# Layer-0 experts in units of two blocks, with paired selector matmuls and the routing moved

**Profile.** One profiled execution on the slowest core, in us unless ns is written; L12 is line 12 of the kernel. 1 busy time (PEld: TensorE's weight loads), 2 busy tenths in 40 slices (PEclk: granted clock), 3 DMA queues, 4 the chain that ended last, 5 costly groups with the idle time before them and its releaser, 6 DMA issues. The chain is left out here.

```text
span 1036.3 us, 18790 instructions
## 1 busy us (share of the span) xinstructions
PE 787.0 (76%) x6193; PEld 539.6 (52%) x6201; DVE 591.0 (57%) x1294; ACT 402.6 (39%) x719; POOL 345.4 (33%) x297
## 2 busy tenths in 40 slices
PE   6927469966999999946999985724204999999991
PEld 5616335643333333323777754613202999999991
DVE  2263646645666665563999983474631555555552
ACT  1221124433545454434777753421121333333330
POOL 4020220001232322232667572047771333333331
PEclk9965569976989999976999996955556999999996
DMA  9210013310000000003544440030161011110106
GB/s 273 72 35 22 0 22 45 47 13 0 1 1 1 1 1 1 0 1 44 78 59 66 61 61 0 0 121 27 39 198 27 22 27 28 27 26 24 27 15 127
DMA packets 134722, 42.45 MB, mean 41 GB/s; under 512 B 119022, under 2 KB 130414, under 8 KB 134638
## 3 DMA queue, kind: packets, MB, share of 16 engines
q1 hardware_dynamic: 123950, 34.29, 17.5%
q0 software_dynamic: 4608, 4.79, 1.4%
q10 hardware_dynamic: 6096, 2.47, 1.0%
HBM read 22.05 MB, written 7.96 MB: 29 GB/s over the span
## 5 line engine op out<-in xcount | busy, mean ns | idle before, releaser
L1302 POOL DMA_INDIRECT outs<-x_yg,x_yid x80 | 76.5, 957 | 158.7 <-DVE x_yg L1403 146.5
L1362 PE MATMUL PS<-w,x_hid 128*128 x960 | 126.0, 270 | 0.6 <-DVE x_xs L1392 0.6
L1316 ACT ACTIVATE x_sil<-PS 128x512 f32<-128x512 f32 x120 | 71.7, 597 | 131.7 <-PE PS L1348 131.5
L1362 PEld LDWEIGHTS PS<-w,x_hid 128*128 128x128 f32 x960 | 119.4, 191 | 4.4 <-issue 0.8
L1347 PE MATMUL PS<-x_xs,whi 128*128 128x256 f16 x440 | 103.1, 274 | 1.0 <-DVE x_xs L1392 1.0
L1774 POOL TENSOR_TENSOR d_hwo<-d_tq,d_wb 128x512 f32<-128x512 f32 (+1 forms) x40 | 51.9, 1297 | 152.8 <-ACT d_wb L1727 99.0
L1348 PE MATMUL PS<-x_xs,wlo 128*128 128x256 f16 x440 | 102.7, 273 | 0.0
L1653 DVE TENSOR_TENSOR d_tq<-d_sil,PS 128x512 f32<-128x512 f32 (+2 forms) x88 | 60.4, 686 | 71.0 <-ACT d_sil L1719 64.6
L1411 DVE TENSOR_TENSOR x_hid<-x_sil,PS 128x512 f32<-128x512 f32 x80 | 55.1, 688 | 67.2 <-ACT x_sil L1316 67.1
L1719 ACT ACTIVATE d_sil<-PS 128x512 f32<-128x512 f32 (+2 forms) x88 | 52.6, 598 | 86.8 <-PE PS L1489 86.7
L1101 POOL DMA_INDIRECT rows<-ROW,r_pos x64 | 67.9, 1061 | 26.4 <-issue 18.6
(11 more groups left out here) (309 smaller groups left out, 1622.6 us busy)
## 6 DMA issues: line engine op xcount, KB each, us to landing
KB<-in_w SPq DMA_DIRECT2D x8, 704.0 KB, 5.3
KB<-e_kq SPq DMA_DIRECT2D x72, 64.0 KB, 2.8
VBE<-e_vs SPq DMA_DIRECT2D x36, 128.0 KB, 3.7
IM<-in_x SPq DMA_DIRECT2D x8, 512.0 KB, 11.0
x_xt<-rows SPq DMA_DIRECT2D x41, 66.0 KB, 2.0
KB<-c_kq SPq DMA_DIRECT2D x64, 32.0 KB, 2.1
KB<-outs SPq DMA_DIRECT2D x8, 256.0 KB, 4.9
w<-in_w SPq DMA_DIRECT2D x1, 1536.0 KB, 8.1
```

The costliest lines, as they stand in the source:

```text
L1302: nc.gpsimd.indirect_dma_start(out=out_dram, out_offset=bass.IndirectOffsetOnAxis(ap=yid[:, a, b:b + 1], axis=0), in_=yg[:, a, b, :], in_o ...
L1316: nc.scalar.activation(sil[:, q % PAIRS], PS[:, 2 * (q % PAIRS), :], ACT.Silu, scale=1.0 / WSCALE).then_inc(sil_ok, 1)
L1362: last = nc.tensor.matmul(PS[:, outputs(n), b * C:(b + 1) * C], hid_t[0:rows, q % PAIRS, v * ETOK + b * P:v * ETOK + (b + 1) * P], w2[0:ro ...
```

**Timings so far.**

| | before |
|---|---|
| time, median of 3 runs (lowest to highest) | 1038.2 us (1033.95 to 1043.81) |
| the profiled execution: time, span | 1038.08 us, 1036.3 us |
| layer-0 experts' loop, first up to last down | 249.1 to 445 us |
| 330 to 350 us: TensorE, VectorE, ScalarE, GpSimd busy; granted clock | 17.48, 13.99, 10.60, 5.08 us; 1.00 |
| 350 to 370 us: the same | 20.00, 13.23, 10.94, 7.55 us; 1.00 |
| 290 to 310 us: the same | 19.90, 10.64, 8.40, 6.71 us; 0.83 |
| VectorE, one gate or weighting of 128 x 512 | 0.69 us |
| VectorE, one small routing operation of 128 x 64 | 0.22 us |

**Reference program.**

```python
        flat = _rmsnorm(x, ln2_w).reshape(-1, Cx)
        probs = jax.nn.softmax(flat @ router_w.T, axis=-1)
        tp, ti = jax.lax.top_k(probs, TOPK)
        tp = tp / (jnp.sum(tp, axis=-1, keepdims=True) + 1e-09)
        weights = jnp.sum(tp[..., None] * jax.nn.one_hot(ti, NE, dtype=flat.dtype), axis=1)
        out = jnp.zeros_like(flat)
        for e in range(NE):
            hh = jax.nn.silu(flat @ w1[e].T) * (flat @ w3[e].T)
            out = out + weights[:, e:e + 1] * (hh @ w2[e].T)
        return x + out.reshape(Bx, Tx, Cx)
```

**Modification.** The loop runs by units of two blocks (v = 0 and 1, an even and an odd block), six to a group of tokens, the last with one block; 48 units instead of 88 steps. The transposed routing weights are held twice, at partitions 0 to 15 and 64 to 79, and so are the selectors; the two selector matmuls of a unit read different row groups and write banks 4 and 5, between the two blocks' up projections, behind one wait for each bank. The first up matmul of a block now waits for silu to have read its bank, the second for the gate. The steps of routing are placed anew, one to a unit as a rule, and the norm (square, variance, power, scale) of a pair of groups two pairs ahead. Two semaphore waits of `fold` that guard the shared bank are changed with that. Down comes two units later instead of three steps.

```diff
-        SEL0 = tile(top, "SEL0", [2 * NE, ALL0], F16)
+        SEL0 = tile(top, "SEL0", [C + 2 * NE, ALL0], F16)
...
-            LAG = 3
-            K = 2 * NB0
-            NS = NG * NB0
+            LAG = 2
+            UG = (NB0 + 1) // 2
+            NU = NG * UG
+            LEFT = 64
...
-                wh = tile(ctx, "d_wh", [P, PT, 2, NE], F16)
-                wT = tile(ctx, "d_wT", [2 * NE, 2, PT * P], F16)
+                wh = tile(ctx, "d_wh", [P, PT, LEFT + 2 * NE], F16)
+                wT = tile(ctx, "d_wT", [LEFT + 2 * NE, 2, PT * P], F16)
...
+                def blocks(u):
+
+                    g, m = divmod(u, UG)
+                    return [(v, 2 * m + v, u if v == 0 else g * (NB0 - UG) + m) for v in range(2) if 2 * m + v < NB0]
...
+                    def up(u, v, j, i):
+                        g = u // UG
                         at, rows = BLOCKS0[j]
                         tok = slice(g % 2 * GTOK, (g % 2 + 1) * GTOK)
-                        if j == 0:
+                        if v == 0 and u % UG == 0:
                             pe.wait_ge(xs_ok, g + 1)
-                        if s >= 2:
-                            pe.wait_ge(t_ok, s - 1)
-                        for bank, col, ok in ((s % 2, at, up1_mm), (2 + s % 2, ALL0 + at, up3_mm)):
+                        for bank, col, free, ok in ((v, at, sil_ok[v], up1_mm[v]), (2 + v, ALL0 + at, t_ok[v], up3_mm[v])):
+                            if i >= 1:
+                                pe.wait_ge(free, i)
                             nc.tensor.matmul(PS[0:rows, bank, :], WHI0[:, col:col + rows], xs[:, g // 2 % 2, tok], start=True, stop=False)
                             nc.tensor.matmul(PS[0:rows, bank, :], WLO0[:, col:col + rows], xs[:, g // 2 % 2, tok],
                                              start=False, stop=True).then_inc(ok, 1)
-                        if j == 0:
+
+                    def spread(u):
+
+                        g = u // UG
+                        tok = slice(g % 2 * GTOK, (g % 2 + 1) * GTOK)
+                        if u % UG == 0:
                             pe.wait_ge(wT_ok, g + 1)
-                        if s >= 2 and (s - 2) % NB0 % 2 == 0:
-                            pe.wait_ge(hwe_ok, evens(s - 2) + 1)
-                        elif s >= 2:
-                            pe.wait_ge(wb_ok, odds(s - 2) + 1)
-                        nc.tensor.matmul(PS[0:rows, 4 + s % 2, :], SEL0[:, at:at + rows], wT[:, g // 2 % 2, tok], start=True, stop=True)\
-                            .then_inc(wb_mm, 1)
-
-                    def down(s):
-
-                        g, j = divmod(s, NB0)
-                        if j % 2 == 0 and j < NB0 - 1:
-                            return
-                        m = j // 2
+                        if u >= 1:
+                            pe.wait_ge(hwe_ok, u)
+                        if ahead(u, 1) >= 1:
+                            pe.wait_ge(wb_ok, ahead(u, 1))
+                        for v, j, i in blocks(u):
+                            at, rows = BLOCKS0[j]
+                            k0 = v * LEFT
+                            last = nc.tensor.matmul(PS[0:rows, 4 + v, :], SEL0[k0:k0 + 2 * NE, at:at + rows], wT[k0:k0 + 2 * NE, g // 2 % 2, tok],
+                                                    start=True, stop=True)
+                        last.then_inc(wb_mm, 1)
...
-                        if g % 2 == 0 and g // 2 + 1 < NP:
-                            pe.wait_ge(shift_ok, g // 2 + 2)
-                        elif g % 2 == 1 and g // 2 + 1 < NP:
-                            pe.wait_ge(wT_ok, g + 3)
+                        if g % 2 == 1 and g // 2 + 2 <= NP - 1:
+                            pe.wait_ge(shift_ok, g // 2 + 3)
+                        elif g % 2 == 0 and g // 2 + 1 < NP:
+                            pe.wait_ge(wT_ok, g + 4)
...
-                    for s in range(NS + LAG):
-                        p, at = in_pair(s)
-                        if s < NS:
-                            up(s)
-                        if at == 4 and p > 0:
+                    for u in range(NU + LAG):
+                        p, at = divmod(u, 2 * UG)
+                        if u < NU:
+                            for v, j, i in blocks(u):
+                                up(u, v, j, i)
+                                if v == 0:
+                                    spread(u)
+                        if p + 1 < NP:
+                            if at in (0, 1):
+                                turn(p + 1, at)
+                            if at == 2:
+                                logits(p + 1)
+                            if at in (7, 8):
+                                weights(p + 1, at - 7)
+                        if at == 3 and p > 0:
                             fold(2 * p - 1)
-                        if at == 15:
+                        if at == 9:
                             fold(2 * p)
-                        if p + 1 < NP:
-                            if at in (7, 9):
-                                turn(p + 1, (at - 7) // 2)
-                            if at == 11:
-                                logits(p + 1)
-                            if at in (18, 20):
-                                weights(p + 1, (at - 18) // 2)
-                        if s >= LAG:
-                            down(s - LAG)
+                        if u >= LAG:
+                            down(u - LAG)
...
+                    def gate(v, j, i):
+
+                        rows = BLOCKS0[j][1]
+                        dve.wait_ge(sil_ok[v], i + 1)
+                        dve.wait_ge(up3_mm[v], i + 1)
+                        if v == 1 and i >= 2:
+                            dve.wait_ge(hwo_ok, i - 1)
+                        tt(tq[0:rows, v, i % 2], sil[0:rows, v], PS[0:rows, 2 + v, :], ALU.mult).then_inc(t_ok[v], 1)
+
+                    def weigh(j, u):
+                        rows = BLOCKS0[j][1]
+                        dve.wait_ge(t_ok[0], u + 1)
+                        dve.wait_ge(wb_mm, u + 1)
+                        if u >= 3:
+                            dve.wait_ge(dn_mm, u - 2)
+                        tt(hwe[0:rows, u % 3], tq[0:rows, 0, u % 2], PS[0:rows, 4, :], ALU.mult).then_inc(hwe_ok, 1)
...
-                    for s in range(NS):
-                        p, at = in_pair(s)
-                        gate(s)
-                        if s % NB0 % 2 == 0:
-                            weigh(s)
-                        if at == 5 and p > 0:
-                            add(2 * p - 1)
-                        if at == 16:
-                            add(2 * p)
+                    for u in range(NU):
+                        p, at = divmod(u, 2 * UG)
+                        for v, j, i in blocks(u):
+                            gate(v, j, i)
+                            if v == 0:
+                                weigh(j, u)
                         if p + 1 < NP:
-                            for when, routing in ((1, variance), (4, scale), (12, shift), (13, normal), (14, first), (15, second), (17, share)):
+                            for when, routing in ((3, shift), (4, normal), (5, first), (6, second), (7, share)):
                                 if at == when:
                                     routing(p + 1)
-                            if at in (9, 11):
-                                low(p + 1, (at - 9) // 2)
+                            if at in (2, 3):
+                                low(p + 1, at - 2)
+                        if p + 2 < NP:
+                            if at == 9:
+                                variance(p + 2)
+                            if at == 11:
+                                scale(p + 2)
+                        if at == 4 and p > 0:
+                            add(2 * p - 1)
+                        if at == 10:
+                            add(2 * p)
...
-                    def silu(s):
-                        rows = BLOCKS0[s % NB0][1]
-                        act.wait_ge(up1_mm, s + 1)
-                        nc.scalar.activation(sil[0:rows, s % 2], PS[0:rows, s % 2, :], ACT.Silu, scale=1.0 / WSCALE).then_inc(sil_ok, 1)
-
-                    def spread(s):
-
-                        rows, i = BLOCKS0[s % NB0][1], odds(s)
-                        act.wait_ge(wb_mm, s + 1)
+                        nc.scalar.activation(wT[:, p % 2, hf * GTOK:(hf + 1) * GTOK], PS[0:LEFT + 2 * NE, MISC, :], ACT.Copy).then_inc(wT_ok, 1)
+
+                    def silu(v, j, i):
+                        rows = BLOCKS0[j][1]
+                        act.wait_ge(up1_mm[v], i + 1)
+                        if i >= 1:
+                            act.wait_ge(t_ok[v], i)
+                        nc.scalar.activation(sil[0:rows, v], PS[0:rows, v, :], ACT.Silu, scale=1.0 / WSCALE).then_inc(sil_ok[v], 1)
+
+                    def spread(u, j, i):
+
+                        rows = BLOCKS0[j][1]
+                        act.wait_ge(wb_mm, u + 1)
```

(131 more changed lines are left out.)

1 line of the change is left out of this document (removed).

**Predicted.** TensorE, busy nearly all the time in the layer-0 experts (about 196 of 1036 us), was taken to set the end there. Terms -16 - 8 + 37 = +13 us; forecast 1049 us, 8 times in 10 between 1029 and 1062.

**Effect.** Slower: a run takes 3.7% more time than it did.

The changed kernel takes 1069.53 us, median of 4 runs (1062.42 to 1073.8), beside 1039.5 us for the kernel before in the same comparison: a ratio of 1.0368 with a 95% interval of 1.0322 to 1.0414. It is slower by 30 us between the medians, beyond the forecast 1049 us and its upper end of 1062 us. Ratios and intervals are reckoned from fast executions alone, so they are not the quotients of the medians printed beside them (here 1.029).

A forecast was written before the change was run, and what follows sets the result against it.

The forecast's parts named there:

- Selectors: In the layer-0 experts' loop, two selectors in two row groups take one 0.40 us slot: 40 pairs, 16 us less.
- Idle time of before: TensorE's idle time in the layer-0 experts before the change, 8 us, taken off as replaced by the new stalls.
- Stalls: TensorE waits for ScalarE or VectorE at routing steps in the layer-0 loop: 22 us plus 15 us, 37 us more.
- 14 steps placed beside their producers: Second turn, logits, second weights, even fold (three pairs of groups each), odd fold (two): 1.6 us stall each, 22 us.
- the first weights: TensorE's first routing weights, perhaps 5 us late behind exponential, table loads and VectorE steps, three times: 15 us.
- The clock: A lower granted clock after TensorE's stalls would add a few us; not in the sum.
- the sum of +13 us: Net change forecast for the layer-0 experts: -16 selectors, -8 replaced idle time, +37 stalls.
- The strongest way to the other side: VectorE and ScalarE ready sooner, half the stalls, saving wins: about 1018 us; faster by over 1% was given 0.22.

**Why the prediction had the direction right and the size wrong.**

The main cause: the change placed nearly all of TensorE's routing steps in the same unit as the ScalarE or VectorE step that they read. TensorE's queue is in order and sets the end there, so it stood still, 39.7 us in the loop instead of 8.1, and the mean granted clock of the loop fell from 0.96 to 0.91. With only the placement put right, units and paired selectors kept, the kernel took 1021.0 us, 1.2% less than before (interval 0.3 to 2.1%); with the old loop of single blocks and only the placement taken over, it took 1059.8 us, 3.0% more (2.0 to 4.0%).

Step by step:

- Selectors: the forecast took 16 us off, one slot of 0.40 us less in each of 40 units. About 12 to 13 us came. With the stalls gone a unit took 3.26 us instead of 3.58, 0.32 us less, because the selector that went was the cheaper of the two, the one ahead of the projection down. TensorE was then busy for 173.7 us in the loop against 188.8 us before; some 3 of these 15.1 us are not selectors but less time at the lower clock, 11.2 us instead of 17.3. With both selectors in one row group TensorE was busy for 7.8 us more again.
- Idle time of before: 8 us were said to be replaced. Right (8.06 us).
- Stalls: 22 us for 14 steps placed beside their producers and 15 us for the first weights behind exponential, best two and share on VectorE; 37 against 39.7 us measured. The sum is near partly by luck. The 14 measured 0.9 to 1.5 us of idle time each, 17.5 us together and not 22; the first weights measured 5.2 us three times, 15.5 us; and 6.7 us were not forecast, above all 1.1 us of waits in the unit after the table loads, three times, and 1.2 us twice at the first down projection of a group, behind its output copy.
- The clock: this step failed. The forecast named "a few us" for a lower clock after stalls and left them out of the sum of +13 us. TensorE spent 40.9 us of the loop at the lower clock instead of 17.3. By the estimate that half of its busy time there is lost, this cost 17.9 us instead of 8.7, some 9 us more. Against the same matmuls with the routing a unit or more behind, busy for 173.7 us and not 186.0, it cost 12.3 us; that kernel spent 11.2 us at the lower clock, and the same estimate gives 12.3 too.

The account of the loop, against the kernel before: idle time +31.7 us where the forecast had +29; selectors -12 to -13 where it had -16; clock +9 to +10 where it had nothing. Idle time is measured, and so is the busy time, -2.8 us, which the other two share; how they share it is an estimate. Together they make the measured 28.8 us instead of 13. The clock is the largest of the three misses. It alone would have moved the sum from 1038.2 + 13 = 1051 us (1049 was forecast) to about 1060 us, still within the range; the selectors carry it past 1062. The median of before was 1.3 us higher in the comparison, and the medians differ by 30.0 us, 1.2 us more than the two loops. That rest can't be put down to the change, nor can the 1.6 us by which the loop started later: with the same code ahead of it, the loop of the old steps started at 249.1 us in one execution and, with only its routing misplaced, at 239.6 us in another.

That the clock term hangs on the idle time, and is not a second effect of units or row groups, was shown by giving TensorE work of no use in the stalls: 117 more matmuls, and the kernel took 1053.5 us instead of 1069.5, with the loop's clock at 0.98 and the other matmuls some 11 us shorter in all. The Trainium skill, "TensorE: Matmul & The Clock Gate", section "What's actually happening", says that the lower clock is the default and that activity releases it; the traces agree as far as the mean goes, with 0.91 granted where 39.7 us of 225.7 were idle and 0.97 where 8.1 of 181.8 were.

A single selector took 0.40 us where matmuls otherwise start 0.22 us apart. Beside this price stands a rule in the Trainium skill, "TensorEngine Tiling (Array Packing)", section "Key Properties": changing the tiling mode drains TensorE, changing the tile does not. The traces agree as far as they go: a matmul of 16 rows among those of 128 costs a gap of about 0.1 us before and after it, and two in a row pay for it once. No run separates this from another cause of the gaps.

The strongest way to the other side, ScalarE and VectorE ready sooner, so that half the stalls appear and the saving wins at about 1018 us, did not happen with the change. The saving won only once the steps were placed apart, at 1021.0 us.

**What to carry to other kernels.**

When steps of a side chain are laid over the units of a loop, place each consumer in the critical engine's queue at least a whole unit behind its producer, not in the same one; the stall otherwise is what the producer's engine has still queued in that unit, and it is paid each time. One unit may still be short: the first weights, placed one unit behind the VectorE step that feeds them, waited 1.64 us each time. Coarser units may make this worse, since all steps within one unit count as "the same"; that was not tested apart, as more steps stood beside their producers in the units (31.7 us of new idle time) than when the old loop of single blocks took over the placement (15.8 us).

When a forecast holds tens of us of new idle time on TensorE, put the clock into the sum. Its price per us of new idle time was no constant: about 0.3 us for the change against the kernel before (9 for 31.7), 0.39 us for it against the same kernel with the routing a unit or more behind (12.3 for 31.6), and 0.66 us for the old loop of single blocks with the placement taken over (10.5 for 15.8).

**What the hardware showed unexpectedly.**

- Matmuls of no use made a kernel faster: 117 of them in the stalls, 25 us of work, took it from 1069.5 to 1053.5 us, by keeping TensorE's clock up.
- The length of one stall did not tell whether the lower clock would follow. After waits of 1.30 and 1.21 us in two units following one another, with 2.4 us of the logits' narrow matmuls behind the second, the up matmuls started 0.40 to 0.43 us apart instead of 0.22. In the kernel before, the same wait of 1.7 us for the weights was followed by the lower clock twice, at 290 and 392 us, and by the full clock once, at 342 us. At 375.6 us the clock fell with no wait at all, 3.2 us after the start of the logits, 16 matmuls of 8 columns:

```profile
290.10 0.47 PE L1557 MATMUL PS<-IDH,d_wh 128*16 128x128 f16 x4 [1.71 <-DVE d_wh L1644]
290.50 0.69 PE L1488 MATMUL PS<-d_xs,whi 128*126 128x512 f16 x1
290.98 0.63 PE L1489 MATMUL PS<-d_xs,wlo 128*126 128x512 f16 x1
...
342.11 0.39 PE L1557 MATMUL PS<-IDH,d_wh 128*16 128x128 f16 x4 [1.70 <-DVE d_wh L1644]
342.43 0.43 PE L1488 MATMUL PS<-d_xs,whi 128*126 128x512 f16 x1
...
372.38 1.95 PE L1547 MATMUL PS<-RW,d_fT 64*128 64x8 f32 x16
...
377.43 0.61 PE L1488 MATMUL PS<-d_xs,whi 128*128 128x512 f16 x1
377.83 0.63 PE L1489 MATMUL PS<-d_xs,wlo 128*128 128x512 f16 x1
```

  In the changed kernel with each routing step a unit or more behind its producer it fell once in the same way, at 265.9 us, 1.8 us after the start of the logits, and once when both selectors were put in one row group besides, at 269.8 us, 2.4 us after it. So idle time is what took the lower clock from 11 to 41 us of the loop, but it is not all that lowers it; whether the logits had a part in these three falls was not tested.
- A third of what pairing the selectors saved needs no second row group: 0.10 of 0.32 us in a unit came from standing next to each other.
